# A recommender tower on one core: one more table looked up in the last turn, narrower Gram weights, the last layer in column groups

## The chip, the core and the metric

The kernel runs on one core of a Trainium2 chip. The time is that of the device in microseconds (us), from one launch. TensorE (PE in the rows, its weight loads PEld) multiplies, VectorE (DVE) and ScalarE (ACT) move and split data, GpSimd (POOL) issues the gathers, SyncE (SP) issues other DMAs.

## The reference, cut to what matters

A batch of 2048 samples has a dense vector of 128 numbers and 26 ids each. Every id picks a row of 128 numbers of its own table. The 27 vectors of a sample are multiplied with each other, and the 351 products of pairs go through three layers with the dense vector.

```
e = jnp.stack([tbl_0[ids[:, 0]], ..., tbl_25[ids[:, 25]]], axis=1)
combined = jnp.concatenate([dense_features[:, None, :], sparse_features], axis=1)
interactions = jnp.einsum('bfd,bgd->bfg', combined, combined)
interactions_flat = interactions[:, iu0, iu1]
h = jnp.concatenate([z, r_dense_features], axis=1)
h = jnp.maximum(h @ W_top1 + b_top1, 0.0)
h = jnp.maximum(h @ W_top2 + b_top2, 0.0)
y = h @ W_top3
```

## The kernel before, in words

The batch is worked off in 8 turns of 256 samples (`TURNS`, `SPAN`), each of two halves b of 128. A turn brings 26 rows per sample into `vecT`, which holds the 27 vectors of each sample side by side, 32 places apart.

**Gathered rows.** For 16 tables (`GATHER_TABLES`) GpSimd issues one indirect DMA per table and half: 32 in a turn, 256 in all, in one straight line. TensorE transposes them in packs of four (`transpose(turn, b, k)`, k from 0 to 3), and ScalarE or VectorE moves each pack into `vecT`.

**Looked-up rows.** The 10 tables of 1000 rows (`LOOKUP_TABLES`) stay in SBUF, split in a high and a low part. ScalarE spreads ids into a PSUM bank (`spread_ids`), VectorE compares them with row numbers (`make_onehot`, three buffers: one-hot u waits until lookup u-3 is done), TensorE multiplies with both parts (`look_up`, 16 matmuls of 256 columns), and ScalarE moves the result to `vecT` (`move_lookup`).

**Gram matrices.** `gram(turn, b)` multiplies two samples at a time: `vecT` of two samples is the weight (64 columns), 54 columns are moving, and two column halves of the array are used in alternation. ScalarE and VectorE move the results to `gsb`, and nine DMAs per half (`spread_triple`) lay them out as rows of `terms`.

**Layers.** ScalarE rounds `terms` (`high_terms`), VectorE makes the rest (`low_terms`, both of its inputs in SBUF), and TensorE runs layers 1 to 3 of the turn before among the work of this one. `layer3` gives one row of 256 numbers.

**Order.** Everything is written out by hand, and semaphores hold the engines together. A turn of TensorE is: lookups 0 to 6, packs 0 and 1 of half 0, lookup 7, packs 2 and 3, lookups 8 and 9, the first part of layer 1, Gram of half 0, the rest of layer 1, packs of half 1 with layer 2 between them, Gram of half 1, layer 3. On TensorE turns 1 to 7 are one loop. After the last turn SP, ScalarE and GpSimd issue the nine DMAs of half 1 together, TensorE fills the time with 28 matmuls that nobody reads (`WARM`), and layers 1 to 3 of the last turn follow.

Of the kernel before, what the change touches and what calls it, by code (L numbers as in the profile page):

```python
# [23 lines left out]
GATHER_TABLES = [t for t in range(TABLES) if t not in LOOKUP_TABLES]  # L24
# [6 lines left out]

QUADS = 4
# [3 lines left out]
WIDE = 32  # L36
PAIRS, IN_BANK = 16, 8
# [27 lines left out]
def build(nc, dense_t, gather_ids, lookup_ids, gather_tables, lookup_tables, w_terms, w2, b2, w3, out):  # L65
# [4 lines left out]
    with ExitStack() as ctx:  # L70
# [43 lines left out]

        y = gsb[3 * ROWS:3 * ROWS + 1, 0:2, :].rearrange("o v s -> o (v s)")
# [10 lines left out]
        ids_in = [sem(f"ids_in{n}") for n in range(2)]  # L126
        dense_in = sem("dense_in")
# [38 lines left out]
        ACT_TRIPLES, POOL_TRIPLES, SP_TRIPLES = [6, 4], [0, 1, 2, 3], [5, 8, 7]  # L166
# [10 lines left out]
        def pack_moved(turn, b, k):  # L177

            if k in V_PACKS[b]:
                each = [len(v) for v in V_PACKS]  # L180
                return vector_packs, turn * sum(each) + b * each[0] + V_PACKS[b].index(k) + 1
            each = [len(s) for s in S_PACKS]
            return scalar_packs, turn * sum(each) + b * each[0] + S_PACKS[b].index(k) + 1

# [35 lines left out]
        def _(sp):  # L220
            def load_ids(turn, q):

                sp.wait_ge(ids_spread[q % 2], turn * BANK_LOADS[q % 2] + q // 2)
                n = min(2, LOOKUPS - 2 * q)
                ids_to_partitions(sp, turn, 2 * q, n, ids[q % 2][:, 0:n, :]).then_inc(ids_in[q % 2], 16)

# [58 lines left out]
        def _(pool):  # L285
# [9 lines left out]
            for turn in range(TURNS):  # L295
                if turn == 1:
                    pool.wait_ge(idx_in[1], 16)
                for b in range(2):
                    for s, table in enumerate(gather_tables):
                        k = s // PACK  # L300
                        if turn and s % PACK == 0:
# [5 lines left out]
                        ).then_inc(gathered[b][k], 16)  # L307
# [7 lines left out]
        def _(pe):  # L315
            def look_up(turn, u, first=False):
# [7 lines left out]
                if first and u < RAW:  # L324
# [5 lines left out]
                for k in range(BLOCKS):  # L330
                    hot = onehot[u % HOTS][:, k, :]
                    if first and u < RAW:
                        last = pe.matmul(o, raw_table[u][:, k, :], hot.bitcast(fp32),  # L333
                                         start=k == 0, stop=k == BLOCKS - 1)
                        continue
                    pe.matmul(o, table_high[u][:, k, :], hot, start=k == 0, stop=False)  # L336
                    last = pe.matmul(o, table_low[u][:, k, :], hot, start=False, stop=k == BLOCKS - 1)  # L337
                last.then_inc(looked_up, 1)

            def transpose(turn, b, k, first=False):  # L340
                pe.wait_ge(gathered[b][k], (turn + 1) * (16 * pack_slots(k)))
# [9 lines left out]
                for s in range(pack_slots(k)):  # L351
# [3 lines left out]
            def gram_ready_to_go(turn, b):  # L355


                for k in range(max(0, PACKS - 3), PACKS):
                    pe.wait_ge(*pack_moved(turn, b, k))
                if b == 0:  # L360
                    pe.wait_ge(lookup_moved, turn * LOOKUPS + LOOKUPS)
# [60 lines left out]
            def lookups_and_packs(turn, first=False):  # L422
# [7 lines left out]
                for u in range(MID + 1, LOOKUPS):  # L430
# [17 lines left out]
            with pe.Fori(1, TURNS) as turn:  # L448
# [17 lines left out]


            last_turn = TURNS - 1
            pe.wait_ge(high_ready, TURNS * 2)
# [475 lines left out]
```

## Time and profile before

| what | value |
|---|---|
| median of 3 runs | 353.38 us (353.02 to 353.89) |
| the profiled execution: its time, its span | 352.89 us, 351.1 us |
| PE busy | 340.6 us, 97% |
| VectorE busy | 264.2 us, 75% |
| ScalarE busy | 197.7 us, 56% |
| GpSimd busy | 247.2 us, 70% |
| granted clock | 1.000 |

The span is from the first to the last instruction. A busy time is the union of the instructions' times; each matmul's record is longer than its distance to the next, so a busy PE says only that matmuls followed each other. GpSimd's rows show its 256 gathers with about 0.3 us between them.

### The profile page before, as it was taken

Reading aid. Unit: us, or ns where it says so; the run is one execution under the profiler, and the core shown is the slowest. Engines: PE = TensorE matmul, PEld = TensorE weight load, DVE = VectorE, ACT = ScalarE, POOL = GpSimd, SP = SyncE. Lnnn points to the kernel's source line nnn. Section 1 sums busy time; section 2 is a strip of 40 time slices with the busy share of each in tenths; the row PEclk is TensorE's granted clock in tenths of the full one; section 3 lists DMA queues with packets and bytes.
Section 4 is the critical chain, followed back from the end, with each engine's and each line's share of the span. In section 5 each row is a group of like instructions: output and inputs, shape, how many; then the busy total and the mean of one; then the engine's idle time right before and its main releaser. Section 6 shows DMA issues by size and latency. Waiting matters only on the chain.

```text
span 351.1 us, 10355 instructions
## 1 busy us (share of the span) xinstructions
PE 340.6 (97%) x4242; PEld 327.1 (93%) x4242; DVE 264.2 (75%) x221; ACT 197.7 (56%) x358; POOL 247.2 (70%) x267
## 2 busy tenths in 40 slices
PE   8998779999999999999999999999999999999997
PEld 7897769999999999999899999999899999999986
DVE  7999779996597867976598766977689675964421
ACT  4699887764448444564447544574537543473522
POOL 6777777777777777777777777777777777777020
PEclk9999999999999999999999999999999999999999
DMA  7996324352334333352333323352332523222100
GB/s 288 389 370 205 98 58 111 100 157 61 102 102 127 85 81 90 90 150 55 105 103 89 118 70 96 97 157 53 104 85 79 150 60 101 70 67 54 29 22 2
DMA packets 22461, 38.89 MB, mean 111 GB/s; under 512 B 6836, under 2 KB 11692, under 8 KB 22444
## 3 DMA queue, kind: packets, MB, share of 16 engines
q1 hardware_dynamic: 13762, 21.26, 19.2%
q0 software_dynamic: 8320, 16.83, 18.6%
q10 hardware_dynamic: 362, 0.58, 0.5%
q8 instruction: 9, 0.15, 0.2%
q14 instruction: 8, 0.07, 0.1%
HBM read 35.52 MB, written 0.01 MB: 101 GB/s over the span
## 4 chain that ended last, share of the span: by engine, by line
PE 87%; DVE 6%; ACT 4%; issue 2%; DMA 1%; POOL 1%; DVEq 0%; POOLq 0%; ACTq 0%
PE psT L336 18%; PE psT L337 17%; PE psT L374 9%; PE psG L374 9%; PE psM L391 4%; PE psT L333 4%; DVE onehot L530 4%; PE psM L396 4%; PE psM L392 4%; PE psT L352 4%; PE psG L352 3%; PE psM L407 2%; PE psM L408 2%; PE psM L409 2%; PE psM L416 2%
## 5 line engine op out<-in xcount | busy, mean ns | idle before, releaser
L304 POOL DMA_INDIRECT rows<-tbl,idx x256 | 244.2, 954 | 79.3 <-issue 77.4
L530 DVE TENSOR_TENSOR onehot<-psI,row_number 128x2048 fp32r<-128x2048 f32 x79 | 177.3, 2282 | 26.4 <-PE psT L337 18.0
L336 PE MATMUL psT<-onehot,table_high 128*128 128x256 f32 x608 | 149.3, 287 | 1.2 <-DVE onehot L530 0.9
L337 PE MATMUL psT<-onehot,table_low 128*128 128x256 f32 x608 | 146.8, 283 | 0.0
L336 PEld LDWEIGHTS psT<-onehot,table_high 128*128 128x128 f32 x608 | 116.3, 191 | 5.1 <-issue 3.8
L337 PEld LDWEIGHTS psT<-onehot,table_low 128*128 128x128 f32 x608 | 116.5, 192 | 0.0
L704 ACT ACTIVATE vecT<-psT 128x256 f32<-128x256 f32 x80 | 51.0, 638 | 60.4 <-PE psT L337 57.6
L374 PE MATMUL psT<-vecT 128*64 128x54 f32 x1024 | 33.2, 223 | 2.8 <-ACT vecT L704 1.4
L374 PEld LDWEIGHTS psT<-vecT 128*64 128x64 f32 x1024 | 31.2, 138 | 5.1 <-ACT vecT L717 1.6
L374 PE MATMUL psG<-vecT 128*64 128x54 f32 x1024 | 32.8, 222 | 0.2 <-issue 0.2
L374 PEld LDWEIGHTS psG<-vecT 128*64 128x64 f32 x1024 | 31.3, 138 | 0.0
L725 ACT ACTIVATE gsb<-psT 27x432 f32<-27x432 f32 x32 | 16.7, 522 | 22.8 <-PE psT L374 19.5
L391 PE MATMUL psM<-terms_high,w_high 128*128 128x256 f32 x112 | 28.6, 288 | 0.0
L392 PE MATMUL psM<-terms_high,w_low 128*128 128x256 f32 x112 | 27.9, 282 | 0.0
L588 DVE SCALAR_TENSOR_TENSOR h_low<-psM,h_high 128x256 fp32r<-128x256 f32 x30 | 12.7, 422 | 19.9 <-ACT h_high L758 19.7
L508 DVE COPY gsb<-psT 27x432 f32<-27x432 f32 x32 | 19.4, 606 | 9.8 <-PE psT L374 8.1
L758 ACT ACTIVATE h_high<-psM 128x256 fp32r<-128x256 f32 x30 | 11.5, 384 | 25.8 <-PE psM L396 23.7
L678 ACT ACTIVATE psI<-ids 128x512 f32<-128x512 int32 x35 | 23.5, 671 | 1.1 <-DMA ids<-lookup_ids 0.9
L725 ACT ACTIVATE gsb<-psG 27x432 f32<-27x432 f32 x32 | 16.7, 521 | 11.7 <-PE psG L374 11.5
L391 PEld LDWEIGHTS psM<-terms_high,w_high 128*128 128x128 f32 x112 | 21.3, 190 | 0.4
L717 ACT ACTIVATE vecT<-psG 128x512 f32<-128x512 f32 x32 | 21.3, 742 | 0.0
L392 PEld LDWEIGHTS psM<-terms_high,w_low 128*128 128x128 f32 x112 | 21.3, 190 | 0.0
(82 smaller groups left out, 396.7 us busy)
## 6 DMA issues: line engine op xcount, KB each, us to landing
ids<-lookup_ids SPq DMA_DIRECT2D x35, 256.0 KB, 3.3
raw_table<-tbl SPq DMA_DIRECT2D x10, 512.0 KB, 10.4
rows<-tbl,idx POOLq DMA_INDIRECT x256
raw_w<-w_terms SPq DMA_DIRECT2D x5, 256.0 KB, 15.3
terms<-dense_t SPq DMA_DIRECT2D x8, 128.0 KB
first_ids<-lookup_ids SPq DMA_DIRECT2D x1, 768.0 KB, 8.6
terms<-gsb SPq DMA_DIRECT2D x16, 39.0 KB
terms<-gsb SPq DMA_DIRECT2D x16, 36.0 KB
```

Source lines behind the costliest of these rows:

```text
L304: pool.indirect_dma_start(out=rows[b][:, s, :], out_offset=None, in_=table, in_offset=bass.IndirectOffsetOnAxis(ap=idx[:, 2 * turn + b, s: ...
L336: pe.matmul(o, table_high[u][:, k, :], hot, start=k == 0, stop=False)
L337: last = pe.matmul(o, table_low[u][:, k, :], hot, start=False, stop=k == BLOCKS - 1)
L352: last = pe.transpose(pack_bank(b, k)[:, s * P:(s + 1) * P], rows[b][:, k * PACK + s, :], ident[:, :])
L374: last = pe.matmul(gram_banks(r)[64 * t:64 * t + 64, h, g * 2 * VECTORS:(g + 1) * 2 * VECTORS], vecT[:, at:at + 2, :].rearrange("d s v -> ...
L391: pe.matmul(o, w1_high[:, j, w], terms_high[:, :, j, :], start=j == 0, stop=False)
L392: pe.matmul(o, w1_low[:, j, w], terms_high[:, :, j, :], start=False, stop=False)
L530: dve.tensor_tensor(onehot[u % HOTS][:, :, :], (psM[:, 0, 0:SPAN] if first and u == 0 else psI[n][:, u % 2, :]) .unsqueeze(1).to_broadcast ...
L678: act.activation(psI[q % 2][:, 0:n, :], ids[q % 2][:, 0:n, :], ACT.Copy).then_inc(ids_spread[q % 2], 1)
L704: act.activation(vecT[:, :, 1 + GATHERS + u], psT[:, u % 2, 0:SPAN], ACT.Copy)\
L717: act.activation(*pack_places(b, k), ACT.Copy).then_inc(moved, 1)
L725: last = move_gram(lambda to, of: act.activation(to, of, ACT.Copy), b, r, q)
```

## The change

Table 24 (`EXTRA`) is gathered last in each half, and in the last turn it isn't gathered: its rows are loaded over the first table's (`load_extra_table`, after lookup 0 of that turn), split in the course of the turn (`high_extra`, `extra_to_bank`, `low_extra`), and looked up as an eleventh lookup. The last rows that are still gathered, of the table before it in half 1, are a pack alone (`transpose_last_rows`, `move_last_rows`), and pack 3 of half 1 is transposed later. For this TensorE's last turn is written out behind a loop over turns 1 to 6. In all turns Gram weights have 59 columns for 64, and layer 3 is four matmuls of 64 columns, each into its own column group, for one of 256. At the end ScalarE issues three of the nine DMAs (two before), GpSimd three (four before), and the rounding of half 0 of the last `terms` stands behind Gram of half 1.

```diff
-GATHER_TABLES = [t for t in range(TABLES) if t not in LOOKUP_TABLES]
+EXTRA = 24
+GATHER_TABLES = [t for t in range(TABLES) if t not in LOOKUP_TABLES + [EXTRA]] + [EXTRA]
+LAST_ROWS = GATHERS - 2
+PAIR_WIDE = WIDE + VECTORS
-        y = gsb[3 * ROWS:3 * ROWS + 1, 0:2, :].rearrange("o v s -> o (v s)")
+        y = sbuf("y", [P, SPAN // QUADS])
-        ACT_TRIPLES, POOL_TRIPLES, SP_TRIPLES = [6, 4], [0, 1, 2, 3], [5, 8, 7]
+        ACT_TRIPLES, POOL_TRIPLES, SP_TRIPLES = [6, 4, 3], [2, 1, 0], [5, 8, 7]
+            def load_extra_table(turn):
+
+                sp.wait_ge(looked_up, turn * LOOKUPS + 1)
+                sp.dma_start(raw_table[0][:, :, :].rearrange("p k d -> p (k d)"), extra_table).then_inc(extra_in, 16)
-                    for s, table in enumerate(gather_tables):
+                    for s, table in enumerate(gather_tables[:GATHERS - 1] if last else gather_tables):
+            def transpose_last_rows(turn):
+
+                pe.wait_ge(scalar_gram, turn * 4 + 2)
+                pe.wait_ge(vector_gram, turn * 4 + 2)
+                pe.wait_ge(last_rows_in, 16)
+                pe.transpose(psG[:, 0, 0:P], rows[1][:, LAST_ROWS, :], ident[:, :]).then_inc(pack_ready, 1)
-                            last = pe.matmul(gram_banks(r)[64 * t:64 * t + 64, h, g * 2 * VECTORS:(g + 1) * 2 * VECTORS],
-                                             vecT[:, at:at + 2, :].rearrange("d s v -> d (s v)"),
+                            last = pe.matmul(gram_banks(r)[64 * t:64 * t + PAIR_WIDE, h,
+                                                           g * 2 * VECTORS:(g + 1) * 2 * VECTORS],
+                                             vecT[:, at:at + 2, :].rearrange("d s v -> d (s v)")[:, 0:PAIR_WIDE],
             def layer3(m):
+
+                n = SPAN // QUADS
                 for k in range(CHUNKS2):
                     pe.wait_ge(mlp_moved, m * STEPS + CHUNKS1 + k + 1)
-                    last = pe.matmul(psM[0:1, 0, 0:SPAN], w3s[:, k:k + 1], h2[:, k, :],
-                                     start=k == 0, stop=k == CHUNKS2 - 1)
+                    for q in range(QUADS):
+                        last = pe.matmul(psM[ROWS * q:ROWS * q + 1, 0, 0:n], w3s[:, k:k + 1],
+                                         h2[:, k, q * n:(q + 1) * n], start=k == 0, stop=k == CHUNKS2 - 1)
+            lookups_and_packs(last_turn, lookups=LOOKUPS + 1)
+            layer2(last_turn - 1, 1, FIRST)
+            transpose(last_turn, 1, 3)
+            transpose_last_rows(last_turn)
+            layer2(last_turn - 1, 1, SECOND)
+                    if not more and u == MID:
+                        low_extra()
+                else:
+                    make_onehot(turn, LOOKUPS)
+                    if not more and u == 3:
+                        high_extra()
+                    if not more and u == 4:
+                        extra_to_bank()
-                act.activation(y, psM[0:1, 0, 0:SPAN], ACT.Copy).then_inc(mlp_moved, 1)
+                act.activation(y[:, :], psM[:, 0, 0:SPAN // QUADS], ACT.Copy).then_inc(mlp_moved, 1)
```

On VectorE, in the last turn, these are the rows from one-hot 3 to Gram of half 0, first of the kernel before.

```order
L530 TENSOR_TENSOR onehot<-psI,row_number 128x2048 [waits looked_up,ids_spread1]
L530 TENSOR_TENSOR onehot<-psI,row_number 128x2048 [waits looked_up,ids_spread0] x2
L530 TENSOR_TENSOR onehot<-psI,row_number 128x2048 [waits looked_up,ids_spread1] x2
L530 TENSOR_TENSOR onehot<-psI,row_number 128x2048 [waits looked_up,ids_spread0]
L582 TENSOR_TENSOR terms_low<-terms,terms_high 128x512 [waits high_ready] x2
L530 TENSOR_TENSOR onehot<-psI,row_number 128x2048 [waits looked_up,ids_spread0]
L588 SCALAR_TENSOR_TENSOR h_low<-psM,h_high 128x256 [waits h1_high_ready]
```

The same place in the changed kernel:

```order
L594 TENSOR_TENSOR onehot<-psI,row_number 128x2048 [waits looked_up,ids_spread1]
L594 TENSOR_TENSOR onehot<-psI,row_number 128x2048 [waits looked_up,ids_spread0] x2
L594 TENSOR_TENSOR onehot<-psI,row_number 128x2048 [waits looked_up,ids_spread1] x2
L625 TENSOR_TENSOR table_low<-psM,table_high 128x1024 [waits extra_in_bank,extra_high]
L594 TENSOR_TENSOR onehot<-psI,row_number 128x2048 [waits looked_up,ids_spread0]
L660 TENSOR_TENSOR terms_low<-terms,terms_high 128x512 [waits high_ready] x2
L594 TENSOR_TENSOR onehot<-psI,row_number 128x2048 [waits looked_up,ids_spread0]
L594 TENSOR_TENSOR onehot<-psI,row_number 128x2048 [waits looked_up,ids_spread1]
L666 SCALAR_TENSOR_TENSOR h_low<-psM,h_high 128x256 [waits h1_high_ready]
```

The low part of the extra table now stands between one-hot 7 and one-hot 8, and an eleventh one-hot behind the tenth.

On ScalarE, behind the last Gram matrices, the issue of its DMAs and the rounding of `terms`, before:

```order
L769 ACTIVATE gsb<-psM 1x256 [waits y_stored,mlp_ready]
L215 DMA terms<-gsb 20x384 [waits vector_gram,scalar_gram]
L215 DMA terms<-gsb 14x384
L773 DMA y_out<-gsb 1x256 [waits mlp_moved]
L754 ACTIVATE terms_high<-terms 128x384 [waits pool_spread_in,spread_in1]
```

and in the changed kernel:

```order
L865 ACTIVATE y<-psM 128x64 [waits y_stored,mlp_ready]
L230 DMA terms<-gsb 20x384 [waits vector_gram,scalar_gram]
L230 DMA terms<-gsb 14x384
L230 DMA terms<-gsb 11x384
L869 DMA y_out<-y 4x64 [waits mlp_moved]
L850 ACTIVATE terms_high<-terms 128x384 [waits spread_in0]
L850 ACTIVATE terms_high<-terms 128x384 [waits pool_spread_in,spread_in1]
```

The DMA of 11 rows came over from GpSimd, where it was the last of four, and the rounding of half 0 stands ahead of that of half 1.

## Rows read from the trace of the kernel before

**Rows 1.** Timeline, PE: start us, us, instruction; turns 5 and 7 begin.

```profile
213.51 0.39 PE L336 MATMUL psT<-onehot,table_high 128*128 128x256 f32 x1
...
294.18 0.39 PE L336 MATMUL psT<-onehot,table_high 128*128 128x256 f32 x1
```

**Rows 2.** Timeline, GpSimd: gathers of turns 6 and 7, idle before in brackets.

```profile
269.46 1.30 POOL L304 DMA_INDIRECT rows<-tbl,idx  x1 [0.30 <-issue]
271.06 0.94 POOL L304 DMA_INDIRECT rows<-tbl,idx  x1 [0.30 <-issue]
...
283.54 0.94 POOL L304 DMA_INDIRECT rows<-tbl,idx  x1 [0.30 <-issue]
...
308.53 0.94 POOL L304 DMA_INDIRECT rows<-tbl,idx  x1 [0.30 <-issue]
309.77 1.38 POOL L304 DMA_INDIRECT rows<-tbl,idx  x1 [0.30 <-issue]
```

**Rows 3.** Timeline, VectorE: `low_terms` (turn 6), one-hots and `low_terms` (turn 7).

```profile
269.26 1.28 DVE L582 TENSOR_TENSOR terms_low<-terms,terms_high 128x512 fp32r<-128x512 f32 x2
...
296.47 13.28 DVE L530 TENSOR_TENSOR onehot<-psI,row_number 128x2048 fp32r<-128x2048 f32 x6 [1.90 <-PE psT L337]
309.67 1.28 DVE L582 TENSOR_TENSOR terms_low<-terms,terms_high 128x512 fp32r<-128x512 f32 x2
310.87 2.28 DVE L530 TENSOR_TENSOR onehot<-psI,row_number 128x2048 fp32r<-128x2048 f32 x1
```

**Rows 4.** Timeline, PE: packs 2 and 3 of half 1 in turn 6.

```profile
286.24 1.04 PE L352 MATMUL psT<-ident,rows 128*128 128x128 f32 x8
```

**Rows 5.** Timeline, turn 0: the last gather, and pack 3 of half 1.

```profile
41.91 0.94 POOL L304 DMA_INDIRECT rows<-tbl,idx  x1 [0.30 <-issue]
44.41 0.66 PE L352 MATMUL psT<-ident,rows 128*128 128x128 f32 x4 [0.20 <-DMA rows<-tbl,idx]
```

**Rows 6.** Timeline, turns 1 and 2: long gathers and VectorE beside them.

```profile
67.64 1.28 DVE L582 TENSOR_TENSOR terms_low<-terms,terms_high 128x512 fp32r<-128x512 f32 x2
68.13 1.01 POOL L304 DMA_INDIRECT rows<-tbl,idx  x1 [0.30 <-issue]
72.24 1.21 DVE L573 TENSOR_TENSOR w_low<-raw_w,w_high 128x1024 fp32r<-128x1024 f32 x1
73.19 1.09 POOL L304 DMA_INDIRECT rows<-tbl,idx  x1 [0.30 <-issue]
...
108.31 1.11 POOL L304 DMA_INDIRECT rows<-tbl,idx  x1 [0.30 <-issue]
```

**Rows 7.** Timeline, PE, last turn: layer 1, Gram of half 1, and after layer 3.

```profile
315.23 0.28 PE L391 MATMUL psM<-terms_high,w_high 128*128 128x256 f32 x1
...
329.72 2.08 PE L374 MATMUL psT<-vecT 128*64 128x54 f32 x64
331.62 2.04 PE L374 MATMUL psG<-vecT 128*64 128x54 f32 x64
...
334.54 0.39 PE L476 MATMUL psI<-terms_high,w_high 128*128 128x256 f32 x1
```

**Rows 8.** Groups of VectorE: a table's low part; busy us, mean ns.

```profile
L555 DVE TENSOR_TENSOR table_low<-psM,table_high 128x1024 fp32r<-128x1024 f32 x10 | 12.2, 1216 | 2.9 <-ACT psM L696 2.9
```

**Rows 9.** The chain that ended last, four pieces of its end: start us, us.

```profile
337.24 2.43 DMA terms<-gsb
339.76 0.53 ACT terms_high L754
...
348.54 0.61 PE psM L416 x2
349.17 0.37 ACT gsb L769
```

**Rows 10.** DMA issues of SP: KB each, median us to landing.

```profile
ids<-lookup_ids SPq DMA_DIRECT2D x35, 256.0 KB, 3.3
raw_table<-tbl SPq DMA_DIRECT2D x10, 512.0 KB, 10.4
```

More of the change, by code:

```diff
@@ L183, in pack_moved, with slots_in_turn @@
             return scalar_packs, turn * sum(each) + b * each[0] + S_PACKS[b].index(k) + 1
+        def slots_in_turn(turn, b, k):
+            last = isinstance(turn, int) and turn == TURNS - 1 and k == PACKS - 1
+            return pack_slots(k) - (1 + b if last else 0)
         def pack_bank(b, k):
@@ L270, in one_turn @@
                     load_ids(turn + 1, 1)
+                else:
+                    load_extra_table(turn)
+                    load_ids(turn, COUPLES)
                 sp.wait_ge(low_ready, turn * 2)
@@ L323, in look_up @@
                     pe.wait_ge(vector_gram, turn * 4 - 1)
-                if first and u < RAW:
+                raw, of = first and u < RAW, u % LOOKUPS
+                if u == LOOKUPS:
+                    pe.wait_ge(extra_low, 1)
+                elif raw:
                     pe.wait_ge(item_in[u], 16)
@@ L331, in look_up @@
                     hot = onehot[u % HOTS][:, k, :]
-                    if first and u < RAW:
-                        last = pe.matmul(o, raw_table[u][:, k, :], hot.bitcast(fp32),
+                    if raw:
+                        last = pe.matmul(o, raw_table[of][:, k, :], hot.bitcast(fp32),
                                          start=k == 0, stop=k == BLOCKS - 1)
                         continue
-                    pe.matmul(o, table_high[u][:, k, :], hot, start=k == 0, stop=False)
-                    last = pe.matmul(o, table_low[u][:, k, :], hot, start=False, stop=k == BLOCKS - 1)
+                    pe.matmul(o, table_high[of][:, k, :], hot, start=k == 0, stop=False)
+                    last = pe.matmul(o, table_low[of][:, k, :], hot, start=False, stop=k == BLOCKS - 1)
                 last.then_inc(looked_up, 1)
             def transpose(turn, b, k, first=False):
-                pe.wait_ge(gathered[b][k], (turn + 1) * (16 * pack_slots(k)))
+                slots = slots_in_turn(turn, b, k)
+                pe.wait_ge(gathered[b][k], turn * (16 * pack_slots(k)) + 16 * slots)
                 if k >= 2:
@@ L429, in lookups_and_packs @@
                     transpose(turn, 0, k)
-                for u in range(MID + 1, LOOKUPS):
+                for u in range(MID + 1, lookups):
                     look_up(turn, u, first)
@@ L447, in _ @@
             FIRST, SECOND = range(CHUNKS1 // 2), range(CHUNKS1 // 2, CHUNKS1)
-            with pe.Fori(1, TURNS) as turn:
+            with pe.Fori(1, TURNS - 1) as turn:
                 lookups_and_packs(turn)
@@ L644, in one_turn @@
                     make_onehot(turn + 1, 2)
-                if not more:
-                    low_terms(turn, 0)
-                    dve.wait_ge(high_ready, TURNS * 2)
-                    low_last(COLS, TERMS)
+                else:
+                    low_last_dense()
                 for r in range(2):
@@ L655, in _ @@
             one_turn(TURNS - 1, False)
-            dve.wait_ge(high_ready, TURNS * 2 + 1)
-            low_last(0, COLS)
+            for b in range(2):
+                low_last_pairs(b)
             for c in range(CHUNKS1):
@@ L823, in one_turn @@
                     move_lookup(turn, u)
-                    if u % 2 == 0 and 3 <= u // 2 + 2 < COUPLES:
+                    if u % 2 == 0 and 3 <= u // 2 + 2 < COUPLES + (not more):
                         spread_ids(turn, u // 2 + 2)
@@ L845, in one_turn @@
                     pack(turn, 0, k)
-                for u in range(MID + 1, LOOKUPS):
+                for u in range(MID + 1, LOOKUPS + (not more)):
                     move_lookup(turn, u)
@@ L861, in one_turn @@
                 relu2(turn - 1, 0)
+                if not more:
+                    move_last_rows()
                 relu2(turn - 1, 1)
                 if not more:
-                    high_terms(turn, 0)
                     high_last_dense()
@@ L881, in _ @@
             last_turn = TURNS - 1
-            high_last_pairs()
+            for b in range(2):
+                high_last_pairs(b)
             for c in range(CHUNKS1):
```

99 lines of the change are left out of this document (75 added, 24 removed).

## The prediction

> **What bounds the kernel now.** I read the timeline of TensorE first, turn by turn. Turn 5 begins at 213.51 and turn 7 at 294.18 [rows 1], so a turn is 40.33 us. Inside it one matmul follows the other, and the list of waits has none of TensorE between 150 and 300 us: from turn 1 on TensorE sets the time.
>
> Then GpSimd, for it looks half idle (70% busy) and isn't. From 271.06 to 308.53 lie 30 gathers: 1.249 us each, the 0.30 between them included, with no wait [rows 2]. 32 of them are 39.97 us, and one in each turn is stretched, 1.30 for 0.94: 40.33. So GpSimd runs at TensorE's pace. How far ahead is it? The last gather of turn 6 ends at 284.48 [rows 2]. The packs 2 and 3 are one row from 286.24, 1.04 long [rows 4], four transposes alone 0.66 [rows 5], so pack 3 begins at 286.24 + 0.38 = 286.62, 2.14 us later. In turn 0, where TensorE did wait for the DMA, it was 44.41 - 42.85 = 1.56 [rows 5]. **The spare is 0.58 us**, once, not per turn.
>
> What is the stretched gather? It begins just behind the start of VectorE's pair `low_terms`: 269.46 against 269.26, and 309.77 against 309.67 [rows 2, 3]. Each of the pair lasts 0.68 (1.28 less the 0.60 between them), and the stretch is the end of the first, less 0.12, less the gather's start: 269.94 - 0.12 - 269.46 = 0.36, and 310.35 - 0.12 - 309.77 = 0.46 (row: 0.44). Turn 1 fits as well: a gather from 73.19 under `w_low`, which ends at 73.45, is 0.14 longer [rows 6]. All of these have both inputs in SBUF. One-hots lie over most gathers and stretch none. The Trainium skill's GPSIMD Engine Reference, section Specifications, says that GpSimd shares SBUF interfaces with VectorE when the latter has two SBUF inputs; the trace agrees in the 0.36 us, but only for a gather that begins inside.
>
> **The change, part by part** (against the profiled execution's 352.89, span 351.1; the median is 0.49 above).
>
> *Gram weights.* 64 records for one bank take 331.62 - 329.72 = 1.90 [rows 7], a pair of records 59 ns. If the pace goes with the weight's columns, 5 of 64 are 8%: 0.30 us for a half. By the transposes (128 columns: 1.04 - 0.66 for four, 95 ns [rows 4, 5]) the slope is 36 ns over 64 columns: 0.18. Below stands nothing, if moving columns set the pace. I take 0.25, so 0.5 a turn. The Trainium skill's page TensorE: Matmul & The Clock Gate, section LDWEIGHTS, has a load cost its columns over 1.2 GHz; by it 5 columns would be an estimated 0.27 us for 64 pairs, against my 0.25, and the sum would move by under 0.1.
>
> *Layer 3.* Gram ends at about 331.62 + 1.90 = 333.52, and the next matmul starts at 334.54 [rows 7]: 1.0 us for four records of 256 columns, 0.25 each. Now 16 records of 64 columns: one after the other also 1.0 (no gain); overlapping as Gram's two halves do (30 ns per record of 54 columns) 0.5 and a switch of 0.1. I take 0.6, a gain of 0.4.
>
> *What turns 1 to 6 make of it.* TensorE could do a turn in 40.33 - 0.9 = 39.43. GpSimd needs 39.97 and the stretch, so after the 0.58 TensorE waits for the last pack. Is the stretch still there? From one pack 3 to the next `low_terms` lie one Gram half and one layer 3: the pair comes 0.25 + 0.4 earlier behind the pack, and the pack 0.58 earlier behind the gathers: 1.23 in all, and a gather's period is 1.25. The next gather ahead takes the place of the old one, some 0.2 behind the pair's start, and is held 0.36 as before. The turn stays at 40.33. In turn 1 only Gram of turn 0 counts: the pair at 67.39, the gather from 68.13 now in its second (67.99 to 68.67), stretched by 68.67 - 0.12 - 68.13 = 0.42 for 0.07 [rows 6]. The later gathers slip 0.35: the one that began at 73.19 - 1.25 = 71.94 begins at 72.29 inside `w_low` (now 71.99 to 73.20) and is held 0.79; the one at 73.19 escapes, for its 0.14. Turn 1 costs GpSimd +1.0, turn 2 (0.36 for the 0.17 of 108.31) +0.2, later turns 0. Pack 3 of turn 6 comes +1.2 - 0.58 = **+0.6** us late.
>
> *From there to the last turn's lookups.* Gram and layer 3: **-0.65**.
>
> *The lookups of the last turn.* Cover for the extra table's DMA: issued after lookup 0 (about 296.5), needed by ScalarE at about 302.5. 256 KB of ids land in 3.3, ten tables of 512 KB at once in 10.4 [rows 10]; twice 3.3 is 6.6, and alone it should be less. Counted at nothing. The splitting on ScalarE lies beside lookups. VectorE is another matter: its one-hots 3 to 8 stand without a gap from 296.47 for 13.28 us, 2.21 each, then the pair, then one-hot 9 from 310.87 to 313.15 [rows 3]. Behind it TensorE does lookup 9, and layer 1 starts at 315.23 [rows 7], 2.08 after the one-hot's end. So VectorE bounds this stretch already. It gets `low_extra` in front of one-hot 8 (1.22 [rows 8]) and an eleventh one-hot (2.21): the last one-hot ends at 313.15 + 3.43 = 316.58, and with the same 2.08 layer 1 starts at 318.66: **+3.4**. If TensorE alone counted, it were one more lookup, at most those 2.0, less one transpose of 0.1: +1.9, the lower bound. The other 1.5 us are a wait that isn't in the trace now.
>
> *The rest of the last turn.* Two Gram halves **-0.5**. One transpose fewer against one more switch between transposes and layer 2: 0. The pack alone hides beside half of layer 2's second chunk (6 matmuls, 0.7 us) if ScalarE is free; at worst +0.3. The two gathers that are left out bring GpSimd's end 2.5 us forward, but TensorE is later than they are by then: nothing.
>
> *The end.* GpSimd's fourth DMA, issued at 337.24, took 2.43 to land, and ScalarE started at 339.76 [rows 9]. The fourth goes to ScalarE's queue as a third issue; its issues stand 0.5 apart or more, so I take **-0.45** (from 0 to -0.95). Last layer 3: 0.61 for its second half [rows 9], of which 0.15 go; the move of 64 columns for 256 from 0.37 to about 0.23: **-0.3**. The rounding of half 0 fits in the wait for the DMAs.
>
> **Sum:** +0.6 - 0.65 + 3.4 - 0.5 - 0.45 - 0.3 = **+2.1**, 355.0 for the profiled execution, 355.5 beside the median. I predict 355.4.
>
> **Rivals.**
> 1. *The gathers get through unstretched* (not slower). The pair's shift of 1.23 sits near the edge of a period: if it is below about 1.05, the earlier gather starts ahead of the pair, and the next falls at its end. For it: it needs only 0.2 less gain or a landing 0.2 slower. Against: turn 1 isn't reached by this. Turns 1 to 6 without any stretch save 1.8 + 1.2 = 3.0 against my count: 352.4. In turns 2 to 6 alone 1.8: 353.6. 10%.
> 2. *VectorE catches up in the last turn*, so that only TensorE's +1.9 is paid: 353.9. Against it stands the gapless 13.28. 8%.
> 3. *59 columns give nothing.* Then turn 1 stays as it was and TensorE saves 0.4 in each of five turns up to pack 3 of turn 6, -2.0 if the pair's smaller shift lets the gathers through, 0 if not: I count -1.0 for +0.6. The three Gram terms of 0.25 behind it fall away: 355.4 - 1.6 + 0.75 = 354.5. The range of this case, 353.5 to 355.5, lies inside mine. 12%.
> 4. *More stretch.* A gather just behind the pair's start is held up to 0.56: five turns by 0.2, +1.0: 356.4. 15%.
> 5. *The extra table lands after 10 us.* It holds ScalarE's queue, behind it the move of lookup 4, and `low_extra` by 2.7: 358. 5%.
>
> The forecast itself has 50%, with a range of its own of 354.6 to 356.2.
>
> **How the numbers follow.** This kernel tells a change from none at about 0.3%, 1.06 us: slower is above 354.44, faster below 352.32. Slower: 46 of the 50, half of rival 3, rivals 4 and 5 and 1 of rival 2, that is 73, less a few for what I did not think of: 0.68. Faster: a third of rival 1 and what I overlooked (4): 0.08. Same: 0.24. For 8 in 10 the range takes in rival 2 and the mild form of rival 1 below and rival 4 above: 353.5 to 357.0.
>
> **What would show it.** TensorE idle before pack 3 of half 1 in turns 2 to 6, with a DMA as releaser; turn length 40.3 with one gather near 1.3; two long gathers in turn 1, one of 1.7; Gram for one bank 1.77; layer 3 at 0.6; in the last turn waits for one-hots 9 and 10, about 1.5 together; layer 1 24.4 after the turn's start for 21.05 (315.23 - 294.18). Wrong it would be by a turn below 40.1, or a last turn without these waits.

## The result, and the profile after

The changed kernel takes **355.81 us** in the median (355.22 to 356.03, 4 runs), the kernel before 353.55 beside it (353.02 to 353.89, 4 runs): ratio **1.0059**, 95% interval 1.0044 to 1.0075. It is slower, by 2.3 us in the medians; the two profiled executions stand 2.9 apart (355.8 against 352.89). The forecast was 355.4. The sum is nearly met, but by misses of opposite sign: -1.8 us in the turns, +1.6 in the last turn's lookups, +1.1 at the end.

Lines of the page of the changed kernel:

```profile
span 354.0 us, 10577 instructions
...
PE 335.4 (95%) x4352; PEld 324.3 (92%) x4352; DVE 267.4 (76%) x223; ACT 199.8 (56%) x363; POOL 243.5 (69%) x264
...
PEclk9999999999999999999999999999999999999999
```

TensorE is busy for 5.2 us less than before and the span is 2.9 longer. The granted clock is full all along (the digit 9), so it has no part in it. Cut into the stretches of the prediction, start of one matmul to start of the next (Gram's end is the start of what follows it on TensorE):

| stretch | before | after | difference | forecast |
|---|---|---|---|---|
| start to pack 3 of turn 6 | 286.68 | 285.44 | **-1.24** | +0.6 |
| to the last turn's lookups | 7.50 | 6.69 | -0.81 | -0.65 |
| to its layer 1 | 21.05 | 26.07 | **+5.02** | +3.4 |
| to the end of Gram of half 1 | 18.36 | 17.94 | -0.42 | -0.5 |
| to the last rounding of `terms` | 6.17 | 6.44 | **+0.27** | -0.45 |
| to the move of y | 9.41 | 9.13 | -0.28 | -0.3 |
| to the end of the span | 1.93 | 2.29 | +0.36 | 0 |
| sum | 351.1 | 354.0 | +2.9 | +2.1 |

**Turns 2 to 6.** TensorE in turn 6 (start us, us, instruction; idle before it and its releaser in brackets):

```profile
285.44 0.65 PE L384 MATMUL psT<-ident,rows 128*128 128x128 f32 x4 [0.34 <-DMA rows<-tbl,idx]
...
288.17 1.94 PE L415 MATMUL psT<-vecT 128*59 128x54 f32 x64
289.94 1.90 PE L415 MATMUL psG<-vecT 128*59 128x54 f32 x64
291.78 0.40 PE L461 MATMUL psM<-h,w3s 128*1 128x64 f32 x16
292.13 0.36 PE L367 MATMUL psT<-onehot,table_high 128*128 128x256 f32 x1
```

Pack 3 now waits for a DMA, where [rows 4] had it wait for nothing. 64 records of Gram take 289.94 - 288.17 = 1.77 for the 1.90 of [rows 7]. GpSimd, at the place where [rows 2] show a gather of 1.30:

```profile
266.52 0.94 POOL L332 DMA_INDIRECT rows<-tbl,idx  x1 [0.30 <-issue]
267.76 0.95 POOL L332 DMA_INDIRECT rows<-tbl,idx  x1 [0.30 <-issue]
269.02 0.95 POOL L332 DMA_INDIRECT rows<-tbl,idx  x1 [0.30 <-issue]
```

and VectorE's `low_terms` beside it:

```profile
267.79 1.30 DVE L660 TENSOR_TENSOR terms_low<-terms,terms_high 128x512 fp32r<-128x512 f32 x2
```

A gather starts 0.03 ahead of the pair, the next at its end. Neither is held, and so it is in turns 3 to 6: pack 3 goes from 125.34 to 285.44 in four turns, 40.03 each for 40.33. In turn 2 one is held 0.15, as one was before (0.17).

**The last turn's lookups.** SP's queue (SPq: issues):

```profile
293.19 6.83 SPq L230 DMA_DIRECT2D terms<-gsb  x9
300.06 0.52 SPq L248 DMA_DIRECT2D raw_table<-extra_table  x1
```

ScalarE:

```profile
303.98 1.06 ACT L781 ACTIVATE table_high<-raw_table 128x1024 fp32r<-128x1024 f32 x1 [3.26 <-DMA raw_table<-extra_table]
...
305.94 1.01 ACT L786 ACTIVATE psM<-raw_table 128x1024 f32<-128x1024 f32 x1
```

VectorE, where [rows 3] show 13.28 us without a gap:

```profile
294.38 11.08 DVE L594 TENSOR_TENSOR onehot<-psI,row_number 128x2048 fp32r<-128x2048 f32 x5 [1.27 <-PE psT L368]
307.06 1.23 DVE L625 TENSOR_TENSOR table_low<-psM,table_high 128x1024 fp32r<-128x1024 f32 x1 [1.59 <-ACT psM L786]
308.20 2.28 DVE L594 TENSOR_TENSOR onehot<-psI,row_number 128x2048 fp32r<-128x2048 f32 x1
310.39 1.28 DVE L660 TENSOR_TENSOR terms_low<-terms,terms_high 128x512 fp32r<-128x512 f32 x2
311.60 4.48 DVE L594 TENSOR_TENSOR onehot<-psI,row_number 128x2048 fp32r<-128x2048 f32 x2
```

and TensorE:

```profile
305.58 0.38 PE L367 MATMUL psT<-onehot,table_high 128*128 128x256 f32 x1 [1.71 <-ACT vecT L795]
...
314.03 0.36 PE L367 MATMUL psT<-onehot,table_high 128*128 128x256 f32 x1 [0.51 <-DVE onehot L594]
```

The table's load is not issued "after lookup 0 (about 296.5)" but at 300.06: SP's queue stands in nine spread DMAs of turn 6 until 300.02. (That 296.5 and the 302.5 of the forecast belong to a turn that begins at 294.18; this one begins at 292.13, which puts them at about 294.5 and 300.5.) It lands at 303.98, 3.26 after ScalarE is ready for it at 300.72. Behind this wait stand the move of lookup 4, so TensorE idles 1.71 ahead of lookup 6, and `low_extra`, so VectorE idles 1.59.

**The end.** The chain that ended last, which answers to [rows 9]:

```profile
338.11 1.07 POOL terms L230 x2
339.18 3.32 DMA terms<-gsb
342.58 0.53 ACT terms_high L850
...
351.71 0.22 ACT y L865
```

GpSimd's last issue comes 1.07 after its first instead of 1.68, but its small DMA of 3 KB takes 3.32 to land, where the last one before the change, of 16.5 KB, took 2.43.

### The profile page after: what moved, and what is told of

Its sections match the earlier page's. It is cut to its first block, busy times and chain, and to the rows that moved or that the text cites. A ratio compares the mean times of both kernels' runs of the same rounds, so it can differ in the third digit from the quotient of the medians.

```text
span 354.0 us, 10577 instructions
## 1 busy us (share of the span) xinstructions
PE 335.4 (95%) x4352; PEld 324.3 (92%) x4352; DVE 267.4 (76%) x223; ACT 199.8 (56%) x363; POOL 243.5 (69%) x264
## 4 chain that ended last, share of the span: by engine, by line
PE 45%; POOL 32%; issue 13%; DMA 5%; DVE 4%; ACT 1%; DVEq 0%; POOLq 0%; ACTq 0%
POOL rows L332 31%; PE psT L367 9%; PE psT L368 9%; PE psT L415 4%; PE psG L415 4%; PE psT L364 4%; DVE onehot L594 3%; DMA rows<-tbl,idx 3%; PE psM L433 2%; PE psG L384 2%; PE psT L384 2%; PE psM L438 2%; PE psM L434 2%; PE psG L480 1%; PE psM L449 1%
## 5 line engine op out<-in xcount | busy, mean ns | idle before, releaser
L332 POOL DMA_INDIRECT rows<-tbl,idx x254 | 241.1, 949 | 78.7 <-issue 75.0
L594 DVE TENSOR_TENSOR onehot<-psI,row_number 128x2048 fp32r<-128x2048 f32 x80 | 179.5, 2281 | 25.5 <-ACT psI L758 13.8
L367 PE MATMUL psT<-onehot,table_high 128*128 128x256 f32 x616 | 151.4, 287 | 4.8 <-ACT vecT L795 1.7
L368 PE MATMUL psT<-onehot,table_low 128*128 128x256 f32 x616 | 148.7, 283 | 0.0
L415 PE MATMUL psT<-vecT 128*59 128x54 f32 x1024 | 31.1, 219 | 2.3 <-ACT vecT L795 1.4
L415 PEld LDWEIGHTS psT<-vecT 128*59 128x59 f32 x1024 | 29.1, 134 | 4.6 <-issue 1.6
L415 PE MATMUL psG<-vecT 128*59 128x54 f32 x1024 | 30.7, 218 | 0.0
L415 PEld LDWEIGHTS psG<-vecT 128*59 128x59 f32 x1024 | 29.3, 134 | 0.2
L758 ACT ACTIVATE psI<-ids 128x512 f32<-128x512 int32 (+1 forms) x36 | 23.8, 662 | 2.5 <-DMA ids<-lookup_ids 2.4
L384 PE MATMUL psT<-ident,rows 128*128 128x128 f32 x126 | 18.1, 276 | 3.9 <-DMA rows<-tbl,idx 3.4
```

The lines of the kernel that those rows point to most:

```text
L332: pool.indirect_dma_start(out=rows[b][:, s, :], out_offset=None, in_=table, in_offset=bass.IndirectOffsetOnAxis(ap=idx[:, 2 * turn + b, s: ...
L367: pe.matmul(o, table_high[of][:, k, :], hot, start=k == 0, stop=False)
L368: last = pe.matmul(o, table_low[of][:, k, :], hot, start=False, stop=k == BLOCKS - 1)
L384: last = pe.transpose(pack_bank(b, k)[:, s * P:(s + 1) * P], rows[b][:, k * PACK + s, :], ident[:, :])
L415: last = pe.matmul(gram_banks(r)[64 * t:64 * t + PAIR_WIDE, h, g * 2 * VECTORS:(g + 1) * 2 * VECTORS], vecT[:, at:at + 2, :].rearrange("d ...
L594: dve.tensor_tensor(onehot[u % HOTS][:, :, :], (psM[:, 0, 0:SPAN] if first and u == 0 else psI[n][:, u % 2, :]) .unsqueeze(1).to_broadcast ...
```

## The experiments

Ratios are to the kernel before on the same chip, whose median was 353.75 beside the first four, 353.87 beside the next four and 353.70 beside the last three. Below, "kernel 3" is that of experiment 3. Where kernels of different groups are compared, go by the ratios and their intervals; a difference of medians is a rougher figure.

**1. Columns alone (e1_gram59).** The kernel before, with only this:

```diff
-                            last = pe.matmul(gram_banks(r)[64 * t:64 * t + 64, h, ...],
-                                             vecT[:, at:at + 2, :].rearrange("d s v -> d (s v)"),
+                            last = pe.matmul(gram_banks(r)[64 * t:64 * t + PAIR_WIDE, h, ...],
+                                             vecT[:, at:at + 2, :].rearrange("d s v -> d (s v)")[:, 0:PAIR_WIDE],
```

> The kernel before with Gram weights of 59 columns alone. My account (load columns set Gram's pace; GpSimd's own pace is the next bound): Gram of one bank 1.77 us for 1.90; the pair of low_terms comes about 0.8 us earlier against the gathers, so it meets the next gather only at its end and stretches it by 0 to 0.2; turns of 40.0 to 40.2 us, TensorE waiting for a gather's DMA before the last pack; the last turn has no new work, so the whole is 1.5 to 2.2 us faster than before (351.2 to 351.9). Rival (columns of the weight don't matter): Gram 1.90, the time as before, 353.4.

352.29 us (352.02 to 352.57), ratio 0.9954 (0.9936 to 0.9971). The 0.26 per half is there, but the gain is under the 1.5 to 2.2 expected: in turns 2 to 6 a gather is still held, by 0.17 to 0.41, and the turns of 40.0 to 40.2 come out at up to 40.37. GpSimd at `w_low` of turn 1:

```profile
72.08 1.73 POOL L305 DMA_INDIRECT rows<-tbl,idx  x1 [0.30 <-issue]
```

**2. Layer 3 alone (e2_layer3).** The kernel before, with layer 3 as four column groups and y as four rows:

```diff
-                    last = pe.matmul(psM[0:1, 0, 0:SPAN], w3s[:, k:k + 1], h2[:, k, :], ...)
+                    for q in range(QUADS):
+                        last = pe.matmul(psM[ROWS * q:ROWS * q + 1, 0, 0:n], w3s[:, k:k + 1],
+                                         h2[:, k, q * n:(q + 1) * n], ...)
-                act.dma_start(out[:, bass.ds(m * SPAN, SPAN)], y)
+                act.dma_start(out[bass.ds(m * QUADS, QUADS), :], y[0:P:ROWS, :])
```

> The kernel before with layer 3 in four column groups alone, and its output moved and stored as four rows. My account: 0.26 us less per turn in the loop (0.95 to 0.69 between Gram's end and the next lookup, since the loop's end shows), so TensorE's turn 40.07 and the stretch of a gather falls from 0.36 towards 0.1; last layer 3 and its move 0.3 less, the store of four rows 0.5 more: 0.8 to 1.6 us faster (351.8 to 352.6). Rival (the groups don't overlap, or the store costs more than all of it): as before or slower, 353.4 or more.

352.40 us (351.27 to 353.03), ratio 0.9956 (0.9941 to 0.9972). TensorE at the turn's end:

```profile
292.02 0.40 PE L418 MATMUL psM<-h,w3s 128*1 128x64 f32 x16
292.74 0.38 PE L336 MATMUL psT<-onehot,table_high 128*128 128x256 f32 x1 [0.32 <-issue]
```

The matmuls take 0.40, but the first lookup follows 0.72 after their start for 0.95 before the edit. In the changed kernel it is 0.35 between turns 6 and 7, where no loop ends (291.78 to 292.13 above), and 0.68 to 0.73 within the loop. I read this as the cost of the loop's end, which lay under the slow layer 3 before; kernel 6, where turn 7 isn't in the loop, has 0.36 ahead of it.

**3. Both, nothing else (e3_both).** TensorE's last turn in the loop, no extra table, the old deal of the last DMAs.

> The kernel before with both, TensorE's loop as it was, no extra table, the DMAs at the end as they were. My account: turns of 40.0 us with no stretched gather, TensorE waits 0.5 us a turn for the last gather in all turns from 2 to 7, pack 3 of turn 7 about 1.6 us earlier than before, the end 0.2 slower by the store and 0.3 faster by Gram: 1.5 to 2.2 us faster than before (351.2 to 351.9), and 4 us faster than the changed kernel. Rival (the changed kernel's loss lies in these two edits, for instance in TensorE's waits for the gathers): 355 or more.

350.93 us (350.51 to 351.53), ratio 0.9916 (0.9900 to 0.9932): 2.8 us faster than before, more than the 1.5 to 2.2 expected, and 4.9 below the changed kernel. All that the change loses lies in the extra table and what came with it.

**4. The extra table's load issued by ScalarE (e4_act_load)** instead of SP, after the move of lookup 0; all else as in the changed kernel:

```diff
-                    load_extra_table(turn)
+                    if not more and u == 0:
+                        act.dma_start(raw_table[0][:, :, :].rearrange("p k d -> p (k d)"), extra_table).then_inc(extra_in, 16)
```

> The changed kernel with the extra table's load issued by ScalarE right behind the move of lookup 0, for SP's queue behind nine DMAs of the spread. Reading of the trace: the load landed 3.9 us after its issue and ScalarE stood 3.3 us for it. If that queue is the cause, the load is issued 5 us earlier, ScalarE doesn't wait, TensorE's gap of 1.9 us before lookup 6 goes, but VectorE's chain (low part of the table, two more one-hots) stays the bound: 1.5 to 1.7 us faster than the changed kernel, 354.1 to 354.4. If the load itself is slow beside the gathers, or TensorE's wait is hidden behind VectorE's chain anyway, under 0.5 us: 355.5.

353.65 us (353.31 to 355.98), ratio 1.0008 (0.9993 to 1.0024). That is 2.2 under the changed kernel in the medians and 1.8 by the ratios, whose intervals lie apart. ScalarE:

```profile
293.90 0.36 ACTq L915 DMA_DIRECT2D raw_table<-extra_table  x1
...
300.08 1.08 ACT L775 ACTIVATE table_high<-raw_table 128x1024 fp32r<-128x1024 f32 x1
```

VectorE:

```profile
293.96 11.08 DVE L588 TENSOR_TENSOR onehot<-psI,row_number 128x2048 fp32r<-128x2048 f32 x5 [1.27 <-PE psT L362]
304.96 1.21 DVE L619 TENSOR_TENSOR table_low<-psM,table_high 128x1024 fp32r<-128x1024 f32 x1
```

ScalarE's wait of 3.26 and VectorE's of 1.59 are gone, TensorE keeps one wait of 0.8 for ScalarE, and the way from the last turn's start to layer 1 is 316.11 - 291.71 = 24.40. The forecast's "layer 1 24.4 after the turn's start" is this kernel, not the changed one, and this kernel cannot be told from the kernel before.

**5. The new deal of the last DMAs alone (e5_tail)**, on top of kernel 3:

```diff
-        ACT_TRIPLES, POOL_TRIPLES, SP_TRIPLES = [6, 4], [0, 1, 2, 3], [5, 8, 7]
+        ACT_TRIPLES, POOL_TRIPLES, SP_TRIPLES = [6, 4, 3], [2, 1, 0], [5, 8, 7]
```

> The two small edits (columns, layer 3 groups) with the last half's spread DMAs dealt as in the changed kernel: ScalarE 3, GpSimd 3, SyncE 3; TensorE's last turn stays in the loop, no table is added. Theory (the new deal is sound in itself, a late instruction fetch lay over it in the changed kernel): last terms_high 0.3 to 0.45 us earlier than in e3_both counted from Gram(7,1), median 350.4 to 350.7, ratio to the kernel before 0.991. Rival (the deal itself is what costs: a third issue on ScalarE of 0.8 us, a slower landing of GpSimd's third): median 351.0 to 351.5, last terms_high 10.0 after Gram(7,1) instead of 9.6.

350.71 us (350.39 to 351.23), ratio 0.9917 (0.9903 to 0.9931): no difference from 3 that can be told. From the start of Gram of half 1 to the last rounding (counted so from here on) are 9.49 us for 9.61, so 0.12 of the 0.45. Kernels 9 and 10 have the new deal too, and 9.53 and 9.52; kernel 7 has the old one, and 9.59. The chain that ended last runs through another queue now:

```profile
332.75 0.83 ACTq L216
333.61 0.81 ACTq L216
334.45 2.73 DMA terms<-gsb
337.20 0.53 ACT terms_high L758
```

ScalarE's issues stand 0.85 apart, not the 0.5 that I took from GpSimd's (the kernel before has 1.66 us for its two), so its third DMA is issued 1.70 after its first and lands at about 337.18, later than GpSimd's last (336.81).

**6. TensorE's last turn written out (e6_unrolled)** behind a loop over turns 1 to 6, in the old order, on top of kernel 3:

```diff
-            with pe.Fori(1, TURNS) as turn:
+            with pe.Fori(1, TURNS - 1) as turn:
+                one_turn(turn)
+            one_turn(TURNS - 1)
```

> The two small edits with TensorE's last turn written out behind the loop, in the old order and with the old deal of the DMAs. Theory (written-out code brings instruction fetches into the end, which lie over the spread DMAs): Gram(7,1) to last terms_high 9.9 to 10.05 us instead of 9.61, median 351.2 to 351.4. Rival (code size has no part in it): time as e3_both, 350.9, with the same number of late 16 KB instruction DMAs.

352.08 us (351.48 to 353.35), ratio 0.9955 (0.9940 to 0.9970): **1.15 slower than 3 without one instruction's work changed.** By the ratios it is 1.4, and the intervals lie apart. From Gram of half 1 to the last rounding are 10.64 us for 9.61, both more than expected. The chain of kernel 3 there:

```profile
335.94 2.28 DMA terms<-gsb
338.30 0.53 ACT terms_high L758
```

of kernel 6:

```profile
335.59 3.30 DMA terms<-gsb
338.97 0.53 ACT terms_high L762
```

and the DMA queues of kernel 6 from 334 to 339 us, where kernel 3 has no row of that kind:

```profile
q8 instruction: 1, 0.02, 1.2%
```

The written-out code brings packets of 16 KB on the queue of instructions, four more over the whole program (13 for 9). One of them runs from 336.58 to 337.54, over the spread DMAs. The Trainium skill's page Runtime: NRT & Kernel Launch, section Terms, says that an engine's instruction memory is refilled in blocks of 16 KiB; the packets of this trace have 16384 bytes each. Over all profiles the time from GpSimd's last issue to its landing sorts by such a packet: 2.26 to 2.43 us in the eight without such a packet there (the kernel before, 1, 2, 3, 5, 7, 9, 10), 2.51 to 3.32 in the five with one (the changed kernel, 4, 6, 8, 11). In kernel 6 the three DMAs ahead of it land in 2.0 to 2.2, as in kernel 3; only the last is late.

What this costs at the end differs from one profile to the next. With the old deal Gram to the last rounding is 9.59 to 9.61 without the packet (7 and 3), 9.75 and 10.64 with it (11 and 6); with the new deal 9.49 to 9.53 without (5, 9, 10), 9.50, 9.96 and 10.05 with it (8, 4 and the changed kernel). The same five kernels are also the five with the written-out turn. So it is shown that the written-out turn costs time; that it does so by the packet is inferred from the sorting, and no run moved the packet alone.

**7. The low part of w2 in four pieces (e7_split_w2)**, on top of kernel 3:

```diff
-                dve.tensor_tensor(w2_low[:, :, :], raw_w2[:, :, :], w2_high[:, :, :].bitcast(fp32), ALU.subtract)\
-                   .then_inc(w2_low_ready, 1)
+                for k in range(CHUNKS1):
+                    last = dve.tensor_tensor(w2_low[:, k, :], raw_w2[:, k, :], w2_high[:, k, :].bitcast(fp32), ...)
+                last.then_inc(w2_low_ready, 1)
```

> The two small edits, and VectorE's subtraction for the low part of w2 in turn 1 in 4 pieces. Theory (a gather that begins under an operation of VectorE with two SBUF inputs is held to the operation's end): gather 55 or its neighbour is stretched by at most 0.25 us instead of 0.48, all of GpSimd's later gathers move up by what is saved, median 0.2 to 0.6 us under e3_both (350.3 to 350.7). Rival (the stretch is a share of the busy time and the pieces add to it what they take away): no difference, 350.9.

350.41 us (350.30 to 350.54), ratio 0.9904 (0.9889 to 0.9918): the lowest median, 0.5 under kernel 3, as expected. But the intervals overlap, so the runs don't show the gain. Kernel 3, GpSimd in turn 1:

```profile
68.18 1.43 POOL L305 DMA_INDIRECT rows<-tbl,idx  x1 [0.30 <-issue]
...
71.16 0.95 POOL L305 DMA_INDIRECT rows<-tbl,idx  x1 [0.30 <-issue]
72.41 1.73 POOL L305 DMA_INDIRECT rows<-tbl,idx  x1 [0.30 <-issue]
```

and its VectorE:

```profile
67.51 1.28 DVE L586 TENSOR_TENSOR terms_low<-terms,terms_high 128x512 fp32r<-128x512 f32 x2
...
70.91 1.27 DVE L573 TENSOR_TENSOR w_low<-psM,w_high 128x512 fp32r<-128x512 f32 x2
72.11 1.21 DVE L577 TENSOR_TENSOR w_low<-raw_w,w_high 128x1024 fp32r<-128x1024 f32 x1
```

The gather at 72.41 is held until 72.11 + 1.21 - 0.12 = 73.20, which makes 1.73 of 0.94. The one at 71.16, under a pair with one input in PSUM, isn't held at all. Kernel 7, GpSimd:

```profile
66.93 1.43 POOL L305 DMA_INDIRECT rows<-tbl,idx  x1 [0.30 <-issue]
...
72.41 0.96 POOL L305 DMA_INDIRECT rows<-tbl,idx  x1 [0.30 <-issue]
```

and VectorE:

```profile
71.46 1.43 DVE L578 TENSOR_TENSOR w_low<-raw_w,w_high 128x256 fp32r<-128x256 f32 x4
```

A gather that begins under one of the pieces is held for a piece at most: 0.02 here, and 0.27 in kernel 10:

```profile
71.89 1.21 POOL L305 DMA_INDIRECT rows<-tbl,idx  x1 [0.30 <-issue]
```

The last gather of turn 1 ends at 83.36 for 84.14. That is not the pieces' doing alone. In kernel 7 turn 1 came earlier against the gathers (`low_terms` at 66.86 for 67.51), and one piece from 71.46 would have held the gather at 72.41 by about 0.14 (an estimate: 71.46 + 1.21 - 0.12 = 72.55). Kernel 5 has `w_low` in one piece, had its gather held 0.16, and ended turn 1's gathers at 83.22, ahead of kernel 7. What the pieces save depends on where the gather falls. The Trainium skill's SBUF — State Buffer, section SBUF: two separate sides, calls the ports that VectorE and GpSimd share an exclusive lock for a whole instruction: whichever starts first has it, the other is blocked. The trace agrees for a gather that begins second (held to the end, not slowed by a share), with an end that lies 0.12 before that of VectorE's row. It shows nothing of the kind where VectorE begins second: in the changed kernel the pair at 267.79, begun 0.03 into a gather, takes 1.30 for 1.28.

The hold is the best supported reading of this record. In the thirteen profiles 85 gathers begin inside a VectorE operation with both inputs in SBUF, at least 0.12 before its end. 82 of them last what the rule gives (operation's end - 0.12 + 0.94) to within 0.02 us; the other three begin less than 0.04 us behind the operation's start and aren't held. No other gather lasts 1.0 us, save the first of each program (1.13 to 1.15).

**8. Without the low part of the extra table (e8_no_low)**, on top of kernel 4.

```diff
-                    if not more and u == MID:
-                        low_extra()
-                    pe.wait_ge(extra_low, 1)
+                    pe.wait_ge(extra_high, 1)
+                    pe.wait_ge(extra_in_bank, 1)
...
-                    last = pe.matmul(o, table_low[of][:, k, :], hot, start=False, stop=k == BLOCKS - 1)
+                    last = pe.matmul(o, table_low[1 if u == LOOKUPS else of][:, k, :], hot, start=False, stop=k == BLOCKS - 1)
```

> As e4_act_load, but the low part of the extra table is left out: VectorE does not work it out, and lookup 10 multiplies with another table's low part in its place (same number of matmuls). Theory (VectorE's chain behind the table, subtraction and then the one-hots, still holds up TensorE in e4_act_load): median 1.0 to 1.4 us under e4_act_load, 352.3 to 352.6. Rival (the rest of the delay is the 16 matmuls and the one-hot alone): at most 0.3 us under it, 353.3 to 353.6.

352.43 us (351.79 to 354.31), ratio 0.9970 (0.9956 to 0.9984), 1.2 under kernel 4. From the last turn's start to layer 1 are 23.29 us for 24.40, and TensorE has no wait left in its list from 290 to 330. Kernel 6 needs 21.07 for ten lookups, so the eleventh alone costs 2.2, as TensorE has no wait in it; `low_extra` and the one-hots that it puts back cost 1.1 more.

**9. Pieces and deal together (e9_all)**, loop kernel without the extra table.

> Columns, layer 3 groups, the subtraction for w2 in 4 pieces and the new deal of the last DMAs, all in the loop kernel without the extra table. Theory (the pieces are worth 0.5, the deal 0.1 to 0.2, and they add): median 350.1 to 350.4, ratio 0.990. Rival (they share one gain, or the deal is worth nothing): 350.4 to 350.9.

350.49 us (349.99 to 350.89), ratio 0.9914 (0.9899 to 0.9930): the rival's range, not the theory's. It cannot be told from 3, 5 or 7, and against 5, which it differs from by the pieces alone, it gains 0.0003 in the ratio.

**10. The same, and half of layer 2's first chunk ahead of pack 3 (e10_all_order)**, in every turn:

```diff
-                for k in range(2, PACKS):
-                    transpose(turn, 1, k)
+                transpose(turn, 1, 2)
                 layer2(turn - 1, 0, SECOND)
+                transpose(turn, 1, 3)
```

> As e9_all, and in every turn the second half of layer 2's first chunk (6 matmuls, 0.79 us) is issued ahead of pack 3 of half 1, where TensorE waits 0.40 to 0.45 us for the last gather, and no longer behind it. Theory (all turns but the last go at GpSimd's pace, so only the last one shows it: pack 3 starts 0.3 to 0.4 later after the last gather, Gram(7,1) follows 2.0 instead of 2.7 behind it): 0.3 to 0.5 us under e9_all, 349.7 to 350.0. Rival (the later pack 3 holds up the Gram and the turn in the loop too): no gain, or turns of over 40.05 us.

350.68 us (349.94 to 351.17), ratio 0.9919 (0.9901 to 0.9936): no gain. That is the rival's result. In the last turn the edit does what was meant. TensorE in kernel 9:

```profile
324.46 0.65 PE L353 MATMUL psT<-ident,rows 128*128 128x128 f32 x4 [0.18 <-DMA rows<-tbl,idx]
...
327.19 0.48 PE L375 MATMUL psT<-vecT 128*59 128x54 f32 x10
```

and in kernel 10:

```profile
325.73 0.65 PE L353 MATMUL psT<-ident,rows 128*128 128x128 f32 x4 [0.18 <-DMA rows<-tbl,idx]
...
327.74 0.48 PE L375 MATMUL psT<-vecT 128*59 128x54 f32 x10
```

Gram follows 2.01 behind pack 3 for 2.73. But the pack itself is 1.27 later. Most of this is lost in turns 3 and 4. GpSimd in turn 3 of kernel 10:

```profile
147.11 1.47 POOL L305 DMA_INDIRECT rows<-tbl,idx  x1 [0.30 <-issue]
```

and VectorE:

```profile
146.49 1.29 DVE L588 TENSOR_TENSOR terms_low<-terms,terms_high 128x512 fp32r<-128x512 f32 x2
```

An earlier TensorE puts `low_terms` earlier, and a gather falls into its second operation and is held 0.53. The next turn has the same: from pack 3 of turn 2 to that of turn 4 are 81.06 us for 79.99 in kernel 9.

**11. The changed kernel with the old deal of the last DMAs (e11_old_deal).**

> The changed kernel with the last half's spread DMAs dealt as before the change (ScalarE 2, GpSimd 4, SyncE 3). Theory (the deal is worth 0.1 to 0.3 and what the end lost is the instruction fetch): median 355.9 to 356.4. Rival (the deal is what cost the end of the changed kernel its 0.4 us): 355.3 to 355.5.

356.25 us (355.54 to 358.68), ratio 1.0099 (1.0066 to 1.0132). The interval overlaps that of the changed kernel, so the medians tell nothing for certain. In the profile the last turn's lookups, which this edit doesn't touch, take 26.74 for 26.07: TensorE waits 2.10 there, not 1.71, behind the same late load. The way from Gram of half 1 to the last rounding is 9.75 for 10.05, with a landing of 2.51 for 3.32: in this execution the packet of instructions (339.35 to 340.45) lay earlier against the last issue (339.73).

## Why the prediction came out right, and where it was wrong

Direction and size held, both by luck. The turns missed by -1.8 us, the last turn's lookups by +1.6, the end by +1.1. The forecast counted the cover for the table's load at nothing, and kernel 4 is the changed kernel with that true: 353.65 us, ratio 1.0008, no slower than the kernel before. So "slower" came about only by a cost that the forecast didn't have.

**What bounds the kernel** was right: TensorE set the turns of 40.33, GpSimd ran just behind, and after the savings TensorE waits for the last gather.

**Gram weights**: 0.26 per half for the 0.25 taken. **Layer 3**: 0.6 was the guess; it is 0.35 with no loop behind it and about 0.7 in the loop. The step lacked the wait of about 0.3 at the loop's end on TensorE.

**"The turn stays at 40.33" failed**, and with it the +0.6 for pack 3 of turn 6, measured at -1.24. The mechanism of the held gather is right, to 0.01 us (1.73 in kernels 1, 3 and 6). The shift was mis-sized: 1.23 in the forecast, and 269.26 - 244.15 = 25.11 from the last gather's end to the pair before against 267.79 - 243.69 = 24.10 after, so 1.01. Layer 3 saves 0.26 in the loop, not 0.4 (0.14 of the miss), and pack 3 starts 1.67 to 1.73 behind the last gather, not the 1.56 of turn 0 (another 0.15); against this, pack 3 of turn 6 began at 286.68 before the change, 0.06 later than the forecast had it. That is rival 1's mechanism, with its edge ("below about 1.05"), in turns 2 to 6; it had 10%. The -1.24 is made of +0.45 for GpSimd in turn 1 (forecast +1.0), nothing in turn 2 (+0.2), -1.22 in turns 3 to 6 (0), and -0.47 for the spare (-0.58).

**Turn 1** failed as well, for a cause that stays open. The forecast's gather held 0.79 came in kernels 1, 3 and 6. In the changed kernel turn 1 began its pair at 66.82, ahead of the forecast's 67.39, and the gather at 72.36 was held 0.15; kernels 4, 8 and 11, with the same turns 0 and 1, have their pairs at 66.73 to 66.79 and the same hold of 0.14 to 0.15. Kernels 3, 5 and 9 share the code of turn 0, with the old order of gathers, and have 67.51, 67.84 and 67.03: there the start of turn 1 varies from one execution to the next, and which gather is caught varies with it. Why the four kernels with table 24 gathered last begin turn 1 so early and so alike no run shows.

**The lookups of the last turn**: "the cover for the extra table's DMA, counted at nothing" failed. The cost was not the transfer (3.9 us, below the bound of 6.6) but the queue: nine spread DMAs of turn 6 stand on SP ahead of it until 300.02. It costs 26.07 - 24.40 = 1.67 us in the profiles, 1.8 by the ratios and 2.2 in the medians (kernel 4); kernel 11, with the same late load, loses 2.3 in its profile. Rival 5 saw ScalarE's queue held up, but for a slow landing. Without the late load the sum of the step was right, +3.35 for +3.4, but its parts were not: the lookup itself costs 2.2, not at most 1.9, and what VectorE adds is 1.1, not 1.5 (kernel 8).

**The end**: -0.45 forecast, +0.27 measured. Two things failed in it. ScalarE's issues are 0.85 apart, so that even undisturbed the new deal is worth 0.12 (kernel 5); and the written-out turn costs 1.0 there in kernel 6 and, by 10.05 against the 9.49 of kernel 5, about 0.5 in the changed kernel, most likely by the packet of instructions (though kernel 8 has one too, and 9.50). The forecast priced the code at nothing. The last layer 3 gave 0.27 and the smaller move 0.15, but the store of four rows took 0.51 back: its issue lasts 0.56 for 0.23, and from its end to the end of the span are 1.48 for 1.30. I had left it out.

So the 4.9 us between kernel 3 and the changed one are, in medians: 1.15 for the written-out turn (6), about 0.35 for the lookup less the gathers it spares and the new deal (8 against 6), 1.2 for VectorE's chain (4 against 8) and 2.2 for the late load (changed against 4). By the ratios they are 1.4, 0.5, 1.3 and 1.8; the second can't be told from nothing, as its intervals overlap, while the other three lie apart. The saving of 2.8 by the small edits stands against it. The trade of the eleventh lookup shows in the profiles of 8 and 6: it costs 2.2 ahead of layer 1, and 1.1 come back between there and Gram of half 1, where kernel 6 waits 0.8 for the last gather. Most of what the spared gathers give goes unused: in the changed kernel's last turn GpSimd ends at 321.24 for 324.89, and pack 3 starts 10.16 after that.

## What to carry to other kernels

- Ask of a new DMA which DMAs stand ahead of it in its engine's queue, each with its own issue time (here nine by 0.76 us), before asking how long it flies.
- When a saving brings two engines to the same pace, the next time is decided by which instruction starts inside which. An estimate good to 0.25 us cannot say it: state both sides of such an edge with chances near each other. Cutting a long operation with two SBUF inputs into pieces bounds the hold (0.79 in one piece, 0.02 and 0.27 in four); that it shortens the kernel isn't shown.
- Writing out a loop's last turn wasn't free here, where small DMAs end the critical path: 1.15 us. Compare with a version that only writes it out.

## What the runs showed of the hardware that I had not expected

- A gather was held only by a VectorE operation with both inputs in SBUF, and only if it began inside it (82 of 85 such gathers, to within 0.02 us); a 128x1024 subtraction in one piece held it 0.14 to 0.79 us, in four pieces 0.02 and 0.27.
- GpSimd's last small DMA landed 2.26 to 2.43 us after its issue with no 16 KB packet of instructions near it, and 2.51 to 3.32 with one.
- Storing 1 KB as four rows took 0.56 us of ScalarE's queue at the kernel's end, as one row 0.23.
